# Layer-norm variance sums on four 64x64 tiles in a windowed-attention kernel, with new orders, stages and PSUM banks

**Trace summary.** How to read it: one execution, slowest core, us unless ns; L and a number is a source line. 1 busy time by engine, 2 the same in 40 slices (tenths; PEclk the granted TensorE clock), 3 DMA queues, 4 the chain that set the end, 5 groups by cost and what they waited for, 6 DMA issues and landing times.

```text
span 732.5 us, 26586 instructions; the slowest of 8 cores (729.2 to 732.5 us)
## 1 busy us (share of the span) xinstructions
PE 700.2 (96%) x10326; PEld 478.4 (65%) x10326; DVE 551.4 (75%) x984; ACT 590.3 (81%) x907; POOL 449.7 (61%) x457
## 2 busy tenths in 40 slices
PE   3989899999999999999999999999999999999986
PEld 1567576766766766766776677667667666666642
DVE  2368878787788788787888887878877887887731
ACT  2335678898898897898898988989978888887884
POOL 2247566667657667766667677676666676576530
PEclk9959889999999999999999999999999999999997
DMA  8430000001001000001000000000010010011010
GB/s 173 117 71 15 15 16 30 15 17 41 23 27 39 26 23 28 18 20 30 16 17 30 16 27 23 16 30 16 17 43 24 24 43 27 25 35 36 24 46 25
DMA packets 19853, 23.95 MB, mean 33 GB/s; under 512 B 5656, under 2 KB 18901, under 8 KB 19605
## 3 DMA queue, kind: packets, MB, share of 16 engines
q1 hardware_dynamic: 19291, 21.80, 11.0%
q10 hardware_dynamic: 442, 0.46, 0.2%
HBM read 5.65 MB, written 2.60 MB: 11 GB/s over the span
## 4 chain that ended last, share of the span: by engine, by line
PE 92%; issue 3%; DVE 2%; DMA 1%; POOL 1%; ACT 1%; ACTq 0%; DVEq 0%; POOLq 0%
PE psum L1026 17%; PE psum L1013 15%; PE psum L1043 10%; PE psum L952 9%; PE psum L999 5%; PE psum L1098 5%; PE psum L1058 5%; PE psum L983 5%; PE psum L1087 5%; PE psum L1112 4%; PE psum L1077 4%; PE psum L962 2%; PE psum L1102 2%; DMA idx<-in_L_conv_rel_index 1%; DVE S L756 1%
## 5 line engine op out<-in xcount | busy, mean ns | idle before, releaser
L417 POOL TENSOR_TENSOR S<-S,mx 98x588 f32<-98x588 f32 x192 | 229.4, 1195 | 142.2 <-DVE mx L770 142.0
L584 ACT ACTIVATE E<-psum 113x588 f32<-113x588 f32 x192 | 126.7, 660 | 72.1 <-PE psum L1026 71.3
L1026 PEld LDWEIGHTS psum<-consts,S 98*113 98x113 f32 x1152 | 134.8, 180 | 70.8 <-issue 70.7
L756 DVE TENSOR_TENSOR S<-psum,bias 98x588 f32<-98x588 f32 x192 | 143.2, 767 | 48.1 <-PE psum L1013 47.6
L1026 PE MATMUL psum<-consts,S 98*113 98x98 f32 x1152 | 152.0, 269 | 1.0 <-DVE Qbd L792 0.8
L770 DVE TENSOR_REDUCE mx<-S 98x12 f32<-98x588 f32 x192 | 141.6, 758 | 1.7
L1013 PE MATMUL psum<-Kbd,Qbd 64*98 64x147 f32 x1536 | 134.8, 301 | 1.3 <-DVE S L756 0.8
L1013 PEld LDWEIGHTS psum<-Kbd,Qbd 64*98 64x98 f32 x1536 | 100.8, 163 | 50.7 <-issue 47.4
L400 POOL TENSOR_TENSOR Kbd<-KT,consts 128x588 f32<-128x588 f32 x96 | 112.4, 1171 | 0.0
L429 POOL TENSOR_TENSOR xn<-X,rs 113x343 f32<-113x343 f32 (+3 forms) x112 | 62.9, 587 | 65.9 <-issue 37.5
L822 DVE TENSOR_TENSOR oT<-psum,rsum 96x392 f32<-96x392 f32 x96 | 53.6, 560 | 51.4 <-DMA rsum<-inverse 51.1
(11 more groups left out here) (78 smaller groups left out, 845.9 us busy)
## 6 DMA issues: line engine op xcount, KB each, us to landing
rsum<-inverse SPq DMA_DIRECT2D x96, 122.5 KB, 2.2
out<-X SPq DMA_DIRECT2D x32, 73.5 KB, 1.8
bias<-bias SPq DMA_DIRECT2D x15, 112.5 KB
X<-in_x SPq DMA_DIRECT2D x2, 686.0 KB, 8.1
weights<-in_weights SPq DMA_DIRECT2D x1, 1278.0 KB, 10.0
X<-in_x SPq DMA_DIRECT2D x4, 171.5 KB, 7.0
X<-in_x SPq DMA_DIRECT2D x2, 343.0 KB, 8.5
weights<-in_weights SPq DMA_DIRECT2D x1, 639.0 KB, 7.9
```

What stands on the lines that cost most here:

```text
L417: pool.tensor_tensor(s, s, m, ALU.subtract).then_inc(sub_done[half][wh], 1)
L584: act.activation(e, s, ACT.Exp).then_inc(exp_done[half][wh], 1)
L756: dve.tensor_tensor(strided(S[:, b, w, 0, 0, 0:1], [[KEYS, 2], [2 * KEYS, 2 * HP], [1, N]]), strided(home(f"scores{half}{wh}")[0:MQ, 0, 0: ...
L1026: last = pe.transpose(to[0:M2, n // 4, 128 * (n % 4):128 * (n % 4) + MQ], strided(S[:, j.mod(2), w, h, 0, 0:1], [[1, M2]]), ident[0:MQ, 0:MQ])
```

**Old kernel.**

| | before |
|---|---|
| median of 3 runs | 733.98 us |
| lowest and highest run | 733.48, 734.29 us |
| profiled execution, span | 732.5 us (slowest core; all cores 729.2 to 732.5) |
| mean granted TensorE clock, cores | 0.975 to 0.986 |
| TensorE matmul busy | 700.2 us, 96% |
| ScalarE busy | 590.3 us, 81% |
| VectorE busy | 551.4 us, 75% |
| GpSimd busy | 449.7 us, 61% |
| chain that ended last | TensorE 92%, issue 3%, VectorE 2%, DMA 1%, GpSimd 1%, ScalarE 1% |

**Reference program.**

```python
def layer_norm(x, g, b):
    mu = x.mean(-1, keepdims=True)
    var = x.var(-1, keepdims=True)
    return (x - mu) * jax.lax.rsqrt(var + 1e-05) * g + b

x = x + window_attention(layer_norm(x, g1, b1), qkv_w, qkv_b, proj_w, proj_b, table, index, shifted)
x = x + (gelu(layer_norm(x, g2, b2) @ w1 + c1) @ w2 + c2)      # 48 -> 192 -> 48

# window_attention: per window of 49 tokens and per head (8 channels each)
#   softmax(q @ k.T / sqrt(8) + bias[head] (+ mask where shifted)) @ v, then the projection
```

**Change tried.** Each variance sum becomes four products. The squares of tokens 0 to 195 stay where they are; those of tokens 196 to 391 are copied by two DMAs of 48 partitions into a new tile with the images exchanged (image 0 to partitions 64 up, image 1 to partitions 0 up). Each product then takes 48 rows, at most 64 output rows and 196 columns, and the four take the four combinations of row half and output half; the results lie in two PSUM banks, and the logarithm reads both. In the last phase the product that adds the mean back (`add_mean`) is a block of its own. The order of the blocks in an iteration, the step that each handles (stage), the PSUM banks and the `freed` waits are set anew on all engines, and so is the place of the early loads of the attention bias on the DMA queue (SyncE).

```diff
+        sx1 = sb("sx1", [R, HT])
+        sx2 = sb("sx2", [R, HT])
...
-        HOME = dict(attend0=2, attend1=4, center=3, down=7, project=3, qk=0, scores00=3, scores01=6,
-                    scores10=4, scores11=5, turn00=5, turn01=0, turn10=0, turn11=6, up=1, upc=0, value=2,
-                    var1=6, var2=5)
+        HOME = dict(scores00=1, scores01=5, scores10=4, scores11=1,
+                    turn00=1, turn01=4, turn10=5, turn11=6,
+                    attend0=3, attend1=7, center=3, down=0, project=7,
+                    qk=1, up=3, upc=0, value=4, var1=1, var2=5)
...
 # SyncE
-            sp.wait_ge(spread_out, 16 * WIN)
-            load_bias(sp, 0)
-            copy_bias(sp, 0, range(1, 4))
-            load_x(0, 3)
-            copy_bias(sp, 0, range(4, 8))
-            for part in range(len(LOAD)):
-                load_x(1, part)
-            store_tables()
-            load_bias(sp, 2)
-            load_bias(sp, 1)
+            def first_bias():
+                sp.wait_ge(spread_out, 16 * WIN)
+                load_bias(sp, 0)
+                copy_bias(sp, 0, range(1, 4))
+                load_x(0, 3)
+                copy_bias(sp, 0, range(4, 8))
+                for part in range(len(LOAD)):
+                    load_x(1, part)
...
+            def exchange(j, squares, crossed, done, taken, landed):
+                sp.wait_ge(done, gv(j, 1, 1))
+                if not j.before(1):
+                    sp.wait_ge(taken, gv(j, 1, 0))
+                for r in (0, HI):
+                    sp.dma_start(crossed[r:r + C], squares[HI - r:HI - r + C, HT:TOK]).then_inc(landed, 16)
...
             def iteration(s0, s1, s2, s3, s4, s5, s6, s7, s8):
+                if s5:
+                    exchange2(s5)
+                if s0:
+                    exchange1(s0)
+                if s7:
+                    finished(s7)
                 if s4:
-                    finished(s4)
-                if s1:
-                    shift_sums(s1, 1)
-                if s0:
-                    shift_sums(s0, 0)
+                    shift_sums(s4, 0)
+                    shift_sums(s4, 1)
...
+            sweep(iteration, {12: lambda: copy_bias(sp, 1, range(1, 2)), **{12 + k: (lambda k=k: copy_bias(sp, 2, range(k, k + 1))) for k in range(1, 8)},
+                              1: first_bias, 4: store_tables, 6: later_biases})
...
 # ScalarE, log_var
-                act.activation(va[:, :], src[0:R, 0, 0:TOK], ACT.Ln, bias=eps[:, 0:1], scale=1.0 / C)\
+                act.activation(va[:, :].rearrange("p (a n) -> p a n", a=2), src[0:R, 0:2, 0:HT], ACT.Ln, bias=eps[:, 0:1], scale=1.0 / C)\
...
 # TensorE
-            def summed(to, x):
-                return mm(to[0:R, 0, 0:TOK], ones[:, 0:R], x, start=True, stop=True)
+            def summed(to, squares, crossed):
+                for k, x in enumerate((squares[:, 0:HT], crossed)):
+                    for i in range(2):
+                        r, n = HI * (i ^ k), HI if i == 0 else C + 1
+                        last = mm(to[HI * i:HI * i + n, k, 0:HT], ones[r:r + C, 0:n], x[r:r + C], start=True, stop=True)
+                return last
...
             def var1(j):
                 pe.wait_ge(sq1_done, gv(j, 1, 1))
+                pe.wait_ge(exchanged1, gv(j, 32, 32))
...
 # constants
-        ones[r:r + C, r:min(r + HI, R)] = 1.0
+        ones[r:r + C, 0:HI] = 1.0
```

More of the change, by code:

```diff
@@ L190, in build @@
         bank = [psum[:, k] for k in range(8)]
-        HOME = dict(attend0=2, attend1=4, center=3, down=7, project=3, qk=0, scores00=3, scores01=6,
-                    scores10=4, scores11=5, turn00=5, turn01=0, turn10=0, turn11=6, up=1, upc=0, value=2,
-                    var1=6, var2=5)
+        HOME = dict(scores00=1, scores01=5, scores10=4, scores11=1,
+                    turn00=1, turn01=4, turn10=5, turn11=6,
+                    attend0=3, attend1=7, center=3, down=0, project=7,
+                    qk=1, up=3, upc=0, value=4, var1=1, var2=5)
         def home(name):
-            return psum[:, HOME[name]:min(HOME[name] + 2, 8)]
+            return psum[:, HOME[name]:min(HOME[name] + 4, 8)]
         def strided(ap, dims):
@@ L239, in build @@
         fc2_mm, x2_done = sem("fc2_mm"), sem("x2_done")
+        exchanged1, exchanged2 = sem("exchanged1"), sem("exchanged2")
         SETS = ((0,), (1, 2))
[L242 to L246, removed]
+        FOLD, BIASES = ((7, 0), (0, 0), (0, 320)), (4, 5, 5)
+        SPREAD, GATHER, CLEARED = (0, 4, 5, 6, 0), (5, 6), 2
         KEPT = (3, 6, 7)
@@ L313, in store_tables @@
                                  gath[r + HEADS:r + NPH * HEADS, p // 4, 0:N * n]).then_inc(gat_out, 16)
-                sp.wait_ge(gat_out, 16 * len(PART))
             def shift_table():
@@ L338, in _, with later_biases @@
             spread_table()
-            sp.wait_ge(spread_out, 16 * WIN)
-            load_bias(sp, 0)
-            copy_bias(sp, 0, range(1, 4))
-            load_x(0, 3)
-            copy_bias(sp, 0, range(4, 8))
-            for part in range(len(LOAD)):
-                load_x(1, part)
-            store_tables()
-            load_bias(sp, 2)
-            load_bias(sp, 1)
+            def first_bias():
[6 more added lines that the diff above has]
+                    load_x(1, part)
+            def later_biases():
+                sp.wait_ge(gat_out, 16 * len(PART))
+                load_bias(sp, 2)
+                load_bias(sp, 1)
             def wrap_rows(t, pair):
@@ L372, in finished, with exchange1, exchange2 @@
                     wrap_rows(j.t, j.pair)
-            def iteration(s0, s1, s2, s3, s4, s5, s6, s7, s8):
-                if s4:
-                    finished(s4)
-                if s1:
-                    shift_sums(s1, 1)
-                if s0:
-                    shift_sums(s0, 0)
-            sweep(iteration, {8: lambda: copy_bias(sp, 1, range(1, 2)), **{8 + k: (lambda k=k: copy_bias(sp, 2, range(k, k + 1))) for k in range(1, 8)}})
+            def exchange(j, squares, crossed, done, taken, landed):
[4 more added lines that the diff above has]
+                    sp.dma_start(crossed[r:r + C], squares[HI - r:HI - r + C, HT:TOK]).then_inc(landed, 16)
+            def exchange1(j):
+                exchange(j, sq1, sx1, sq1_done, var1_mm, exchanged1)
+            def exchange2(j):
+                exchange(j, sq2, sx2, sq2_done, var2_mm, exchanged2)
+            def iteration(s0, s1, s2, s3, s4, s5, s6, s7, s8):
+                if s5:
[4 more added lines that the diff above has]
+                    finished(s7)
+                if s4:
+                    shift_sums(s4, 0)
+                    shift_sums(s4, 1)
+            sweep(iteration, {12: lambda: copy_bias(sp, 1, range(1, 2)), **{12 + k: (lambda k=k: copy_bias(sp, 2, range(k, k + 1))) for k in range(1, 8)},
+                              1: first_bias, 4: store_tables, 6: later_biases})
             sp.wait_ge(stored, 2 * 16 * STEPS)
@@ L450, in iteration @@
             def iteration(s0, s1, s2, s3, s4, s5, s6, s7, s8):
+                if s2:
+                    less_maximum(s2, 0, 1)
+                if s0:
+                    normal1(s0)
+                if s1:
+                    spread_k(s1, 0)
+                if s2:
+                    less_maximum(s2, 0, 0)
+                    less_maximum(s2, 1, 0)
                 if s4:
[L452 to L455, removed]
+                    normal2(s4)
+                if s2:
+                    less_maximum(s2, 1, 1)
                 if s1:
[L457 to L465, removed]
+                    spread_k(s1, 1)
             sweep(iteration)
@@ L607, in hidden_ab @@
                     act.wait_ge(fc2_mm, gv(j, 1, 0))
-                act.activation(hAB[:, :, :], home("up")[:, :, 0:TOK], gelu, bias=b1c[:, t, 0:1]).then_inc(hAB_done, 1)
+                act.activation(hAB[:, :, :], home("up")[:, 0:2, 0:TOK], gelu, bias=b1c[:, t, 0:1]).then_inc(hAB_done, 1)
             def hidden_c(j):
@@ L623, in iteration @@
             def iteration(s0, s1, s2, s3, s4, s5, s6, s7, s8):
+                if s5:
+                    exponentials(s5, 0, 1)
                 if s6:
+                    log_sums(s6, 0)
+                    inverse_sums(s6, 0)
+                if s7:
+                    log_var2(s7)
+                if s2:
+                    log_var1(s2)
+                if s7:
+                    inverse_std2(s7)
+                if s6:
+                    log_sums(s6, 1)
                     inverse_sums(s6, 1)
                 if s5:
[L627 to L635, removed]
+                    exponentials(s5, 0, 0)
                     exponentials(s5, 1, 0)
[L637 to L640, removed]
                 if s7:
@@ L644, in iteration @@
                     normal_table()
+                if s1:
+                    square1(s1)
+                if s2:
+                    inverse_std1(s2)
+                if s6:
+                    square2(s6)
+                if first_block(s0):
```

(148 more changed lines are left out.)

**Estimate beforehand.** The prediction took TensorE to bound the kernel: 734 us, less 24 for shorter sums, plus 7 for start and end, gave 717; 2 more for late ScalarE made 719 us, with 706 to 734 in 8 of 10 cases.

**After the run.** Run time went up by 13.7%.

The changed kernel takes 834.67 us (median of 4 runs, 833.57 to 839.84), against 734.13 us (4 runs) of the kernel before on the same chip: the ratio is 1.1372, 95% interval 1.133 to 1.141. That is 100 us slower, where 719 us were forecast.

A forecast was written before the change was run, and what follows sets the result against it.

The forecast's parts named there:

- TensorE bounds the kernel, so shorter sums shorten it: Variance sums on TensorE: four products on four tiles take 0.42 us instead of 0.67, saving 24 us over 96 sums.
- The 2 us for a late ScalarE: Added to the forecast time: 2 us of waits while ScalarE, at 93% of the new step, runs late now and then.
- In the steady part the new stages leave room for the copies: Between squares and sums, two transposes and two `attend` blocks cover a copy landing 2.2 us after issue; no wait priced.
- The strongest way to a slower kernel: Exchange lands late every step, SyncE issuing in order; TensorE waits 0.7 us a step: 751 us. Slower at all: chance 0.16.
- Start and end, 7 us: Fill and drain: copies lie open, 4 us; the second step's exchange queues behind bias copies and image loads, 3 us.

**Why the prediction was wrong.**

**The main cause.** The kernel became 100 us slower because TensorE waits in most steps for the exchange copies to land (51.0 us in 37 waits between 200 and 700 us) and after some of these waits runs at its lower clock. The wait sits in a closed loop of squares, copies, variance sums, attention and MLP blocks, and squares again, so no engine makes it up. With the copies still made but neither read nor waited for (the variance of half the tokens then comes from the other image), the kernel took 717.4 us; without copies 714.7 us; with copies and waits 834.7 us.

**TensorE bounds the kernel, so shorter sums shorten it.** Right as to the mechanism: in the same orders, four tiles without copies ran 18.9 us faster than full rows. The forecast took 0.25 us off a sum, from 0.67 to 0.42 us, and so 0.5 us off a step. The commonest step did become 0.50 us shorter, but partly by luck: a pair of sums fell by 0.68 us, from 1.50 to 0.82 us (with full rows in the new orders a sum takes 0.75 and not 0.67 us, and why isn't shown), and `value`, right behind the sums, grew by 0.18 us, where the forecast had the other products unchanged. Of the 24 us forecast 19 came, since a few steps grew. The 2 us for a late ScalarE were more than needed: without copies, TensorE waited 0.3 us for it between 200 and 700 us. That four 64x64 tiles work independently is what the Trainium skill states ("TensorEngine Tiling (Array Packing)", The Solution); the pair at 0.82 in place of 1.50 us agrees, a factor of 1.8 where each product has half the columns.

**In the steady part the new stages leave room for the copies.** This is the step that failed. The argument set TensorE's blocks between the squares and the sum (two transposes and two `attend` blocks) against one landing of 2.2 us. In the step at 400 us these blocks and the sum with the earlier copies gave 3.3 us of work after the last squares. The way of the last copy was 5.6 us: three issues ahead of it on SyncE, so that its own started at 402.15 us, 1.9 us after the squares, and then 3.75 us to its landing. The last copy of a step landed 3.0 us after its issue in the median between 200 and 700 us, and not 2.2; with that it would be 4.9 us. TensorE idled 2.57 us there, and 51.0 us in sum between 200 and 700 us. With SyncE issuing the first layer norm's copies first, 42 us came back; with those copies alone (the second layer norm then sums uncopied squares), TensorE waited 0.5 us for copies between 200 and 690 us. So the first exchange has room and the second has not: its squares come last in ScalarE's order, and even with the first layer norm's copies out ahead of them, its own came 0.95 us too late in the step looked at.

**The strongest way to a slower kernel.** It was named rightly (late copies, SyncE issuing in order at half a microsecond each) and priced at 0.7 us a step, 751 us. The steps grew by 1.7 us on average over those before, and by 2.2 us over those without copies ((715.3 - 611.5) / 47). The wait itself was priced too low: 51.0 us in 500 us at 15.2 us a step is about 1.5 us a step. The rest is the lower clock, which the price left out: by the mean clock of 0.95 against 0.99 without copies, it took about 0.6 us a step, an estimate. The loop pays for both, as the next squares wait for the late sum: TensorE runs `value`, `down_c` and the transposes behind it, and ScalarE runs the exponentials and GELU behind those and only then squares. When added products filled the wait, the clock stayed at 1.00 and the kernel took 839.0 us; the products cost as much as they gave back, so what the lower clock alone costs of the 100 us stays open.

**Start and end, 7 us.** Mis-sized: the start became 20.9 us longer, taken at the first step's GELU (the table load behind it starts at 87.76 us before, at 108.62 after). The new orders make up 6 to 9 us of it (93.88 us with four tiles and 96.33 us with full rows, both without copies). The copies and waits add some 15 us, because the second step's copies are issued only at 31.35 us, behind the bias copies and image loads: with the copies made but not waited for, that GELU came at 92.52 us. Over the first 100 us TensorE is busy for 70.6 us at a mean clock of 0.78, against 77.5 us at 0.86 without copies. The forecast had this queue at 3 us. The end didn't change: from the last step's GELU to the end of the span it was 7.7 us before and 7.9 us after.

**New orders, stages and banks.** Not priced in the forecast; with the old sums in the new orders the kernel took 733.6 us, 3 us less than before (ratio 0.9954).

The account by the ratios: orders -3 us, four tiles -19 us, copies and the waits for them +123 us; together +101 us.

**What to carry to other kernels.**

In a software pipeline that is full on one engine, a new transfer is priced as a deadline and not as busy time: from the end of its producer over all issues that stand ahead of it on its queue to the last landing, against the work that its consumer still has by then. If the consumer feeds the producer of the next round over engines that compute in order, the whole shortfall is paid in every round in which it occurs; a run with the transfer made but unread shows at once whether the wait or the traffic costs. Put the transfer with the earliest data first on the queue (42 us here). Long setup transfers behind the first rounds' urgent ones might save most of the 15 us at the start; no run tested that.

**What the runs showed of the hardware.**

An issue on SyncE took 0.5 to 0.6 us, and the landing hardly follows the size: 2.3 us in the median for 36.8 KB, 2.2 us for 122.5 KB. The Trainium skill says of a DMA on the GpSimd path that its fixed cost is dominated by completion latency, not by setup ("DMA: Bandwidth & Descriptors", Anatomy of one DMA). These copies are SyncE's; their two medians show a fixed part that outweighs the size, but not what it consists of. The landing of a copy ranged from 1.8 to 6.1 us, and the last of four in a row was the slowest: with the two exchanges in the other order, the first three took 1.8 to 1.9 us in the median and the last 2.7 us (200 to 700 us). In the step at 400 us nearly all packets of the four copies had moved by 403.75 us, and the last three came between 404.68 and 404.90 us, after a packet of 16 KB on the instruction queue that began at 403.82 and took 0.88 us. The traces have such a packet about every 8 us (4 to 14), before and after the change. The Trainium skill describes instruction fetch in blocks of 16 KiB over DMA queues ("Runtime: NRT & Kernel Launch", Instruction fetch mechanics), which agrees with their size; that such packets delay urgent copies is a guess from one step, and no run tested it.

In the step at 400 us the granted clock fell to 0.50, the lower of its two levels, after an idle stretch of 2.57 us and was back at 1.00 by 411 us, with TensorE busy throughout from 406.1 us on. The length of one gap doesn't say whether it falls: it fell after 1.89 us of idling at 510 us, and not after 2.25 us at 294 us. The kernel before kept 1.00 from 200 to 650 us, and so did the run with added products from 350 to 650 us.
